# Single-head weighted sum from float16 parts, made on three engines

### What is the reference?

```python
x = xn * gamma + beta                                  # xn: group norm of the inputs
q, k, v = (einsum('bhwc,cd->bhwd', x, w) + bias for each)   # each reshaped to (B, N, C)
attn = softmax(einsum('bic,bjc->bij', q, k) * C ** -0.5, axis=-1)
out = einsum('bij,bjc->bic', attn, v)
return einsum('bhwc,cd->bhwd', out, wo) + bo + inputs
```

### What was edited?

The weighted sum's two factors, `va` and `prT`, are each split into a float16 high part and a float16 low part, and the sum is taken with three float16 matmuls for one product, instead of one float32 matmul. VectorE makes both parts of its nine blocks straight from the bank (a copy, then a subtraction that waits for it). ScalarE copies its nine blocks twice, to float16 and to float32, and GpSimd makes their low part from these two copies. The ring of slots has six places instead of three, and the weighted sum runs four steps behind the transpose instead of two. The values are scaled by powers of two found at the start of the stage and unscaled in the output weights; the exponentials are lifted by 2^14, which the row sums carry too. GpSimd's splitting of K and Q is put in the order of the steps.

```diff
-    RING = 3
+    RING = 6
+    LAG = 4
+    P_LIFT = 14
...
-        va = sb("va", [P, 2, T, C], F32)
+        va = sb("va", [P, 2, 2, T, C], F16)
...
         prT = sb("prT", [P, RING, QC], F32)
+        prT_high = sb("prT_high", [P, RING, QC], F16)
+        prT_low = sb("prT_low", [P, RING, QC], F16)
...
+            def part_block(g, kt):
+
+                n = g * T + kt
+                pool.wait_ge(*moved(g, kt))
+                if n >= RING:
+                    pool.wait_ge(pv, n - RING + 1)
+                nc.gpsimd.tensor_tensor(prT_low[:, n % RING, :], prT[:, n % RING, :], prT_high[:, n % RING, :],
+                                        ALU.subtract).then_inc(parted, 1)
+
+            add_bias(0)
+            for kind, c in KQ:
+                part(0, kind, c)
+            for g in range(CHUNKS):
+                for kt in range(T):
+                    if kt in ACT_MOVES:
+                        part_block(g, kt)
+                    if prepared(g, kt) and prepared(g, kt)[0] in "KQ":
+                        part(g // NQC + 1, *prepared(g, kt))
+                    if prepared(g, kt) == ("M", 0):
+                        add_bias(g // NQC + 1)
...
                 if g * T + kt >= RING:
                     act.wait_ge(pv, g * T + kt - RING + 1)
-                nc.scalar.copy(prT[:, kt % RING, :], bank(g, "T", kt)[:, 0:QC]).then_inc(moved_act, 1)
+                slot = (g * T + kt) % RING
+                nc.scalar.copy(prT_high[:, slot, :], bank(g, "T", kt)[:, 0:QC])
+                nc.scalar.copy(prT[:, slot, :], bank(g, "T", kt)[:, 0:QC]).then_inc(moved_act, 1)
...
                 if g * T + kt >= RING:
                     dve.wait_ge(pv, g * T + kt - RING + 1)
-                nc.vector.tensor_copy(prT[:, kt % RING, :], bank(g, "T", kt)[:, 0:QC]).then_inc(moved_dve, 1)
+                n, slot = g * len(DVE_MOVES) + DVE_MOVES.index(kt), (g * T + kt) % RING
+                nc.vector.tensor_copy(prT_high[:, slot, :], bank(g, "T", kt)[:, 0:QC]).then_inc(halved, 1)
+                dve.wait_ge(halved, n + 1)
+                nc.vector.tensor_tensor(prT_low[:, slot, :], bank(g, "T", kt)[:, 0:QC], prT_high[:, slot, :],
+                                        ALU.subtract).then_inc(moved_dve, 1)
...
-                nc.vector.tensor_tensor(va[:, lb % 2, c * QT:(c + 1) * QT, :],
-                                        bank(lb, "V", c)[:, 0:QC].rearrange("p (t c) -> p t c", c=C),
-                                        r_all[:, layer, 0:1, :].broadcast_to([P, QT, C]), ALU.add).then_inc(va_ready, 1)
+                nc.vector.tensor_tensor(v_whole[:, c % 2, :, :], bank(lb, "V", c)[:, 0:QC].rearrange("p (t c) -> p t c", c=C),
+                                        bv_scaled[:, layer, :, :].broadcast_to([P, QT, C]), ALU.add).then_inc(v_chunk, 1)
+                dve.wait_ge(v_chunk, n + 1)
+                nc.vector.tensor_copy(va[:, lb % 2, 0, rows, :], v_whole[:, c % 2, :, :]).then_inc(v_high, 1)
+                dve.wait_ge(v_high, n + 1)
+                nc.vector.tensor_tensor(va[:, lb % 2, 1, rows, :], v_whole[:, c % 2, :, :], va[:, lb % 2, 0, rows, :],
+                                        ALU.subtract).then_inc(va_ready, 1)
...
-                nc.tensor.matmul(O[:, 0:QC], va[:, lb % 2, kt, :], prT[:, kt % RING, :],
-                                 start=(kt == 0), stop=(kt == T - 1)).then_inc(pv, 1)
+                if kt in ACT_MOVES:
+                    pe.wait_ge(parted, g * len(ACT_MOVES) + ACT_MOVES.index(kt) + 1)
+                else:
+                    pe.wait_ge(*moved(g, kt))
+                nc.tensor.matmul(O[:, 0:QC], va[:, lb % 2, 0, kt, :], prT_high[:, slot, :], start=(kt == 0), stop=False)
+                nc.tensor.matmul(O[:, 0:QC], va[:, lb % 2, 1, kt, :], prT_high[:, slot, :], start=False, stop=False)
+                nc.tensor.matmul(O[:, 0:QC], va[:, lb % 2, 0, kt, :], prT_low[:, slot, :],
+                                 start=False, stop=(kt == T - 1)).then_inc(pv, 1)
...
-                    if kt >= 2:
-                        weighted(g, kt - 2)
-                weighted(g, T - 2)
-                weighted(g, T - 1)
+                    if kt >= LAG:
+                        weighted(g, kt - LAG)
+                for kt in range(T - LAG, T):
+                    weighted(g, kt)
```

More of the change, by code:

```diff
@@ L1 @@
+import math
 from contextlib import ExitStack
@@ L844, in single_head_layers @@
         r_all = sb("r_all", [P, LAYERS, 2, C], F32)
-        w_square = sb("w_square", [P, LAYERS, 2, C], F32)
         c_square = sb("c_square", [P, LAYERS, 4], F32)
@@ L871, in single_head_layers @@
         kT = sb("kT", [P, 2, 2, L], F16)
-        va = sb("va", [P, 2, T, C], F32)
-        pr = sb("pr", [P, 2, QT, L], F32)
+        v_bits = sb("v_bits", [P, 2, LAYERS, C], I32)
+        wv_scaled = sb("wv_scaled", [P, LAYERS, C], F32)
+        bv_scaled = sb("bv_scaled", [P, LAYERS, 1, C], F32)
+        v_unscale = sb("v_unscale", [P, LAYERS], F32)
+        wo_scaled = sb("wo_scaled", [P, LAYERS, C], F32)
+        v_whole = sb("v_whole", [P, 2, QT, C], F32)
+        va = sb("va", [P, 2, 2, T, C], F16)
+        pr = sb("pr", [P, 2, QT, L], F32)
+        early = pr[:, 1, 0, :].rearrange("p (n l c) -> p n l c", l=LAYERS, c=C)
+        v_square, bv_square, row_norm, gamma_wide, ones_wide = (early[:, n, :, :] for n in range(5))
+        v_expo = early[:, 5, :, :].bitcast(I32)
+        v_powers = early[:, 6:8, :, :].bitcast(I32)
+        w_square = pr[:, 1, 1, 0:2 * LAYERS * C].rearrange("p (l k c) -> p l k c", l=LAYERS, k=2)
         prT = sb("prT", [P, RING, QC], F32)
+        prT_high = sb("prT_high", [P, RING, QC], F16)
+        prT_low = sb("prT_low", [P, RING, QC], F16)
         mxp = sb("mxp", [P, NK], F32)
@@ L890, in single_head_layers @@
         scale_chain = sem("scale_chain")
+        v_chain = sem("v_chain")
+        v_scaled = sem("v_scaled")
+        v_column = sem("v_column")
+        v_set = sem("v_set")
+        v_out = sem("v_out")
+        v_chunk = sem("v_chunk")
+        v_high = sem("v_high")
+        halved = sem("halved")
+        parted = sem("parted")
         scaled = sem("scaled")
@@ L927, in single_head_layers @@
         NP = len(PIECES)
-        SCALE_LINKS = 6
+        N_SQUARES = 2 * LAYERS + 4
         ROOT_LINKS = 3 + 3 * NEWTONS
@@ L969, in emptied @@
             if kind == "V":
-                return va_ready, lb * NQC + c + 1
+                return v_chunk, lb * NQC + c + 1
             return kq_ready, lb * len(KQ) + KQ.index((kind, c)) + 1
@@ L991, in bank_free @@
             if before[0] == "norms":
-                return scaled, 1
+                return v_set, 1
             if before[1] == "T":
@@ L1029, in _ @@
             nc.gpsimd.tensor_tensor(c_square[:], c_all[:], c_all[:], ALU.mult).then_inc(squares_set, 1)
+            nc.gpsimd.memset(ones_wide, 1.0).then_inc(squares_set, 1)
+            nc.gpsimd.tensor_tensor(v_square, w_all[:, :, 2, :], w_all[:, :, 2, :], ALU.mult).then_inc(squares_set, 1)
+            nc.gpsimd.tensor_tensor(bv_square, r_all[:, :, 0, :], r_all[:, :, 0, :], ALU.mult).then_inc(squares_set, 1)
+            pool.wait_ge(squares_set, LAYERS + 4)
+            for layer in range(LAYERS):
+                nc.gpsimd.tensor_tensor(gamma_wide[:, layer, :], c_square[:, layer, 0:1].broadcast_to([P, C]),
+                                        ones_wide[:, layer, :], ALU.mult).then_inc(squares_set, 1)
             def add_bias(lb):
@@ L1119, in maxima @@
                     dve.wait_ge(pr_ready, n)
-                nc.vector.tensor_scalar(nmx[:], nmx_lifted[:], UNLIFT, None, ALU.mult).then_inc(max_ready, 1)
+                nc.vector.tensor_scalar(nmx[:], nmx_lifted[:], UNLIFT, P_LIFT * math.log(2.0), ALU.mult, ALU.add).then_inc(max_ready, 1)
             def move(g, kt):
@@ L1186, in values @@
             def values(lb, c):
-                layer = lb // NB
-                dve.wait_ge(v_ps, lb * NQC + c + 1)
-                nc.vector.tensor_tensor(va[:, lb % 2, c * QT:(c + 1) * QT, :],
-                                        bank(lb, "V", c)[:, 0:QC].rearrange("p (t c) -> p t c", c=C),
-                                        r_all[:, layer, 0:1, :].broadcast_to([P, QT, C]), ALU.add).then_inc(va_ready, 1)
+                layer, n = lb // NB, lb * NQC + c
+                rows = slice(c * QT, (c + 1) * QT)
+                dve.wait_ge(v_ps, n + 1)
+                nc.vector.tensor_tensor(v_whole[:, c % 2, :, :], bank(lb, "V", c)[:, 0:QC].rearrange("p (t c) -> p t c", c=C),
[5 more added lines that the diff above has]
+                                        ALU.subtract).then_inc(va_ready, 1)
             def behind(lb, c, part):
@@ L1218, in _ @@
             dve.wait_ge(norms_ready, 1)
-            dve.wait_ge(squares_set, LAYERS + 1)
+            dve.wait_ge(squares_set, N_SQUARES)
             nc.vector.tensor_tensor(norm2[:], Tb[:, 0, 0:2 * LAYERS].rearrange("p (l k) -> p l k", k=2), c_square[:, :, 2:4],
@@ L1236, in _ @@
```

(40 more changed lines are left out.)

### What does the profiler show before the change?

One profiled execution on the slowest core, in us unless ns is written; L12 is line 12 of the kernel. 1 busy time (PEld: TensorE's weight loads), 2 busy tenths in 40 slices (PEclk: granted clock), 3 DMA queues, 4 the chain that ended last, 5 costly groups with the idle time before them and its releaser, 6 DMA issues. The chain is left out here.

```text
span 5891.0 us, 107584 instructions
## 1 busy us (share of the span) xinstructions
PE 5094.2 (86%) x36088; PEld 2080.6 (35%) x36088; DVE 4217.5 (72%) x6089; ACT 3453.1 (59%) x4842; POOL 354.2 (6%) x713
## 2 busy tenths in 40 slices
PE   3998699689959986996899599869979999999998
PEld 1332233222312322332232223223325666666665
DVE  5995799488859957994898599679945555555554
ACT  1777477557737774775577377737754444444443
POOL 1000000000000000000000000000011011111110
PEclk7999799889969997997899699979989999999999
DMA  2000100100010001001000100010000000000001
GB/s 61 2 1 2 25 1 1 23 3 1 2 25 2 1 2 25 2 1 21 6 1 2 25 2 1 2 25 1 1 6 1 1 1 1 1 1 1 1 1 33
DMA packets 49218, 46.42 MB, mean 8 GB/s; under 512 B 13410, under 2 KB 43364, under 8 KB 48740
## 3 DMA queue, kind: packets, MB, share of 16 engines
q1 hardware_dynamic: 48740, 39.83, 4.0%
HBM read 6.17 MB, written 4.72 MB: 2 GB/s over the span
## 5 line engine op out<-in xcount | busy, mean ns | idle before, releaser
L394 ACT ACTIVATE probs<-S 128x768 f32<-128x768 f32 x3456 | 2608.9, 810 | 775.8 <-PE S L690 770.5
L473 DVE TENSOR_REDUCE max_part<-M 128x2 f32<-128x1024 f32 (+1 forms) x1816 | 2216.8, 1221 | 357.8 <-PE M L650 336.5
L650 PE MATMUL M<-ks,qs 48*128 48x512 f16 (+1 forms) x5760 | 1380.6, 391 | 507.9 <-DVE max_part L473 261.3
L699 PE MATMUL O<-probs,v 128*32 128x384 f32 x13824 | 1509.8, 509 | 5.4 <-ACT probs L394 4.4
L483 DVE TENSOR_REDUCE max_part<-M 128x1 f32<-128x512 f32 (+1 forms) x1552 | 1055.6, 680 | 53.4 <-PE M L650 53.4
L690 PE MATMUL S<-qs,ks 50*128 50x384 f16 x6912 | 1037.1, 335 | 36.8 <-ACT probs L394 30.1
L650 PEld LDWEIGHTS M<-ks,qs 48*128 48x128 f16 x5760 | 337.9, 94 | 1808.0 <-DVE max_part L473 1313.4
L1114 DVE TENSOR_REDUCE mxp<-S 128x2 f32<-128x1024 f32 (+1 forms) x432 | 400.3, 954 | 444.2 <-PE S L1276 433.8
L1295 PE MATMUL O<-prT,va 128*128 128x384 f32 x1728 | 685.7, 487 | 0.0
L690 PEld LDWEIGHTS S<-qs,ks 50*128 50x128 f16 x6912 | 346.6, 94 | 614.9 <-ACT probs L394 569.4
L1068 ACT COPY prT<-Tb 128x384 f32<-128x384 f32 x432 | 206.2, 477 | 603.7 <-PE Tb L1284 603.5
(11 more groups left out here) (136 smaller groups left out, 2262.2 us busy)
## 6 DMA issues: line engine op xcount, KB each, us to landing
qs<-q_part SPq DMA_DIRECT2D x192, 72.0 KB, 2.6
ks<-k_part SPq DMA_DIRECT2D x192, 72.0 KB, 2.6
qs<-neg_rows SPq DMA_DIRECT2D x384, 1.5 KB
out_dram<-X SPq DMA_DIRECT2D x4, 1152.0 KB, 10.3
wqkv_all<-in_L_conv_Wqkv_dram SPq DMA_DIRECT2D x1, 192.0 KB
wqkv_all<-in_L_conv_w_qkv_dram SPq DMA_DIRECT2D x1, 192.0 KB
wo_all<-in_L_conv_Wo_dram SPq DMA_DIRECT2D x8, 8.0 KB
wo_all<-in_L_conv_w_out_dram SPq DMA_DIRECT2D x8, 8.0 KB
```

Of the source, the lines that this page charges most:

```text
L394: nc.scalar.activation(probs[:, kt % 2, 2 * hp:2 * hp + 2, :], S[:, 2 * hp:2 * hp + 2, 0:QC], ACT.Exp, scale=UNLIFT).then_inc(exp_done, 1)
L473: nc.vector.tensor_reduce(out, of, axis=AX.X, op=ALU.max).then_inc(a_done, 1)
L650: yield nc.tensor.matmul(M[:, bank, w * keys:(w + 1) * keys], qs[rows, g, qc, pair, t * P:(t + 1) * P], ks[rows, 2 * g + pair, kc * BANK:k ...
L699: mm = nc.tensor.matmul(O[j * HCOL:(j + 1) * HCOL, 0:QC], v[:, kt, g * HG + j, :], probs[:, kt % 2, j, :], start=(kt == 0), stop=(kt == T ...
```

### How fast was the old version?

| what | value |
|---|---|
| time, median of 3 runs | 5907.94 us |
| profiled execution, its time and its span | 5892.8 us, 5891.0 us |
| TensorE busy | 5094.2 us (86%) |
| VectorE busy | 4217.5 us (72%) |
| ScalarE busy | 3453.1 us (59%) |
| GpSimd busy | 354.2 us (6%) |
| single-head stage: first and last weighted sum | 4440.0 us, 5869.3 us |

### Did it help?

Run time went up by 3.4%.

| | before | after |
|---|---|---|
| median | 5912.4 us (5904.9 to 5921.6, 4 runs) | 6113.8 us (6094.3 to 6124.0, 4 runs) |
| profiled execution, time and span | 5892.8, 5891.0 us | 6124.0, 6122.2 us |

The kernel became slower: ratio 1.0336, 95% interval 1.0305 to 1.0367, about 201 us. The two profiled executions lie 231 us apart. The rest is the change's: 11 us more between the end of those layers and the first chunk, and 183.8 us more in the 48 chunks (from the first score matmul of chunk 0's first part to the last weighted sum: 1435.8 us before, 1619.6 after).

What follows compares the result with a forecast made beforehand. TensorE was taken to bound the single-head stage (busy 1382.5 of 1410 us). Some 100 us lost over 48 chunks, plus a few for scaling at the start, gave 6005 us, range 5930 to 6070.

Steps and rivals of the forecast that it cites:

- a bank stays taken longer: In a part's steps, VectorE's move becomes a copy and a dependent subtraction from the bank, 0.56 us each.
- TensorE's saving: Weighted sums: three float16 matmuls cost 0.48 us instead of 0.65 per block, 145 us over 864 blocks, expected not to arrive.
- if the banks come free in time: Strongest opposite case: VectorE's operations overlap or are shorter, TensorE's saving arrives, about 5775 us; faster by over 0.2%: 0.14.
- VectorE's three moves: In a part, three moves of copy plus subtraction end about 7.9 us behind the scores, instead of 6.93.
- What follows the last move in a middle part with two preparing matmuls: Two preparing matmuls (0.65 us each), two weighted sums (0.48), a transpose (0.32): part about 10.6 us, was 10.1.
- The first and last parts of such a chunk: First part waits for projection and residual, about 10.9 us instead of 9.9; last, four weighted sums behind, 12.5 instead of 11.4.
- Chunks with little preparation: Single-head chunks with little preparing work lose about 1 us each, against 2.7 for the others.
- the sum: Losses per chunk added over the 48 single-head chunks: some 100 us.
- The scaling at the start: Scaling at the start adds a few us to the chunks' loss.
- GpSimd, said to fit in the lag: GpSimd's 0.91 us per block fits in the weighted sum's lag of four steps.

### Why the direction was right and the size wrong

Predicted were 6005 us (5930 to 6070), slower because a bank stays taken longer; measured were 6113.8 us, against 5912.4 before. A chunk here is 384 queries, worked on in three parts of six steps; each part begins with scores, and in each step TensorE transposes one block into one of two banks.

**Main cause: forecast, and shown.** VectorE's move of a block became two dependent operations that both read the bank (551 and 557 ns). TensorE has only two such banks for its transposes, so it waits. Put alone into the kernel before, with TensorE's work unchanged, that second operation raised the time from 5910.6 to 6064.9 us. Left out of the changed kernel, it lowered the time from 6113.8 to 5900.9 us, the clock's share (below) included. No run parted the hold on the bank from VectorE's longer work: VectorE goes from its first move to its third subtraction without a gap. With the banks handed back after the copies, the third would come free about 7.3 us behind the scores (an estimate: the third copy ends then) instead of 7.9; before it was 6.9.

**TensorE's saving, said to be 145 us and not to arrive: right, but the held bank is only part of the reason.** Three float16 matmuls follow each other every 0.16 us, so a block costs 0.49 instead of 0.65 us. The stage nevertheless grew, as forecast. But with no low parts made at all, so that no bank was held longer, and TensorE's work that of the change, the kernel gained only 47 us on the kernel before (5860.0 us, where the forecast had about 5775 if the banks come free in time). In a chunk that prepares K or Q the middle part fell by 0.70 of the 0.97 us that its six weighted sums should save, but the first only by 0.22 us, although TensorE's weighted sums there shrank by 1.62 (two of 0.49 us instead of four of 0.65, as the lag of four moves two to the chunk's end). VectorE's maxima put its first move 4.65 us behind the scores as before, and TensorE waited for it.

**VectorE's three moves, forecast to end 7.9 us behind the scores: right.** They ended at 7.91. The Trainium skill, "VectorE: DVE Perf Modes", section "Why PSUM operands drop a tier", holds float32 operands from PSUM to the plain rate; the trace agrees, since the copy to float16 took 551 ns and the one to float32 556.

**What follows the last move in a middle part with two preparing matmuls, forecast to bring it to 10.6 us: too small.** The part took 10.88 us, 2.97 of them behind the last move. The forecast had 2.7, and its terms add up to only 2.58: two preparing matmuls of 0.65 us, two weighted sums of 0.48, a transpose of 0.32. The mis-sized terms are the preparing matmuls, which took 0.74 and 0.75 us to the next matmul, and the transpose, with 0.44: the second preparing matmul started 0.05 us after ScalarE had emptied the first one's bank. The forecast had them at their undisturbed pace. This is read from the trace; no run isolated it. With no low parts made at all the same stretch took 2.97 us too. The first and last parts of such a chunk missed by as much, 11.20 us at full clock instead of 10.9 and 12.83 instead of 12.5.

**Chunks with little preparation, forecast to lose about 1 us: wrong.** At full clock they lost 2.1 to 2.7 us, and the others 3.1 to 3.5 instead of 2.7. The projection stands in every chunk's first part, and that part alone grew by 1.1 to 1.3 us in these chunks; the last grew by another 0.8 to 0.9. With the weighted sum set back to two steps behind the transpose, at full clock, the 48 chunks were 147 us longer than before (1582.8 against 1435.8) where the sum had 100. The kernel before with VectorE's second operation alone, whose chunks became 143.7 us longer at full clock, shows nearly the same.

**The clock, not forecast at all.** TensorE was taken to stay at full clock. With the weighted sum four steps late, a chunk's first four steps hold, behind the scores, only transposes with waits between them, and in 28 chunks the clock fell to half behind them. Setting the lag back to two, all else the same, brought the clock back to 1.00 and took 36.8 us from the chunks. The whole time fell from 6113.8 to 6065.6 us. With the lag of four but without VectorE's second operation the clock stayed at 1.00 too, so it takes both.

**The scaling at the start, "a few" us: 11.** From the end of the eight-head layers to the first score matmul it was 50.3 us before and 60.2 after, and up to the first chunk another 1.5. By the trace about 7.4 of it lie ahead of the first preparing transposes' end, where a chain of small dependent operations finds the scales, and 2.5 between the first value matmul and the first score (5.4 us before, 7.9 after), where each value chunk takes three VectorE operations instead of one.

**GpSimd, said to fit in the lag: right.** Without its subtractions and ScalarE's second copy the chunks took 1620.6 us, with them 1619.6.

The sum thus becomes 147 + 37 + 11 = 195 us beside the 201 measured; the few us left are within the spread of the unchanged layers. The time passed the range's end of 6070 because the loss per chunk was sized too small (147 us, not 100), the clock was not in the sum (37), and the start cost 11 instead of a few.

### What carries over to other kernels?

Where a PSUM bank is handed back by the engine that empties it, count the time until it is handed back, not how busy that engine is: a second operation of 0.56 us per move, on an engine busy 55% of its stage, cost 144 us here. When a change makes the bounding engine cheaper but lengthens the chain that feeds it, write down the chain of one period from one release to the next, and do it for each kind of period. Here moving the weighted sums away from a stretch with waits also cost TensorE's clock, 37 us.

### What did the runs show of the hardware that was not expected?

TensorE's clock fell in the middle of a stage in which it was still busy 88% of the time, and nearly always in the same place: the first parts of chunks, where behind the scores only waiting transposes were left. VectorE's float32 addition of a column from and to SBUF took 619 to 622 ns in every one of 24 before; in the changed kernel, with GpSimd busy 34% instead of 11% of the stage, its median is 1224. The two lines, of the kernel before and of the changed one, give minimum, median and maximum ns:

```profile
L1184 DVE TENSOR_SCALAR ht<-ht,c_all x24: 619/619/622, 4388.9 to 5614.7; 128x768 f32<-128x768 f32 x24
```

```profile
L1239 DVE TENSOR_SCALAR ht<-ht,c_all x24: 619/1224/1230, 4432.4 to 5814.2; 128x768 f32<-128x768 f32 x24
```

"GPSIMD Engine Reference" of the Trainium skill, section "Specifications", lists SBUF interfaces shared with VectorE, with contention in VectorE's two-port modes; the trace fits that. The 14 slow ones all began 0.1 us after the start of a GpSimd subtraction of a block. Where the subtraction began 0.17 us after the addition (6 times), the addition took 619 to 621 ns and the subtraction 1.22 us instead of 0.91. With GpSimd's subtractions and ScalarE's second copy left out, all 24 took 619 to 622 ns. It cost nothing that could be seen here, since VectorE waits for the scores behind it.
